# The pooling scores of an audio tower, written by four column groups of the TensorE array

## The chip, the cores and the metric

The kernel runs on one core of a Trainium2 chip. The metric is device time in microseconds (us) for one execution of the whole program. TensorE multiplies matrices (its weight loads are listed apart, as PEld), VectorE (DVE) and ScalarE (ACT) do elementwise work and copy results out of PSUM, GpSimd (POOL) does the rest, and SyncE (SP) issues loads. Each engine runs its own list of instructions in order; they meet by counting semaphores.

## The reference

The input `x` has 64 clips of 125 frames with 256 features. Two layers follow a pooling stage. Only the pooling is touched here. It puts frames into windows of eight (the last one padded with zeros), scores each frame against the keys with four query heads, takes a softmax over the eight frames of a window, and sums the values with these weights, averaged over the heads:

```python
def _L0_tok_ref(x, q, Wk, Wv):
    B, T, Dm = x.shape
    W = FACTOR                                    # 8
    xw = x.reshape(B, T2, W, Dm)                  # after the padding
    k = jnp.einsum('btwd,ed->btwe', xw, Wk)
    v = jnp.einsum('btwd,ed->btwe', xw, Wv)
    attn = jnp.einsum('hd,btwd->bhtw', q, k) / np.sqrt(Dm).astype(np.float32)
    w = jax.nn.softmax(attn, axis=-1)
    out = jnp.einsum('bhtw,btwd->bhtd', w, v).mean(axis=1)
    return out
```

That makes 64 x 16 = 1024 tokens of 256 features. After them come an attention block, a mixture of experts, a gated attention with a state-space scan, and a second attention with a mixture of experts, each added to its input.

## The kernel before

The tokens stand in `T` = 8 tiles of 128. A tile of the input holds 128 windows of 8 frames, 1 MB, in `frames` (part of `big`). The queries are multiplied into the key weights once (`qk`, 256 features by 4 heads, in two blocks of 128 features), so the scores of a frame are one product of its features with `qk`. The value weights are applied after the pooling.

The loop at L671 is written out by hand with `T + 2` turns, and each engine has its own list for it. In turn i TensorE does, in this order:

1. L679: sixteen transposes of the frames of tile i (8 frames by 2 blocks of features) into PSUM banks 0 to 3. ScalarE copies them out in four pieces to `xwT` (L986, semaphore `xw_copied`).
2. L685: two transposes of the pooled rows of tile i-2, after VectorE's last sum of that tile (`tok_pooled`).
3. L693: the back-transposes of the scores of tile i-1, after ScalarE has copied these scores to `scoresT` (L997, `tok_scores_copied`). The result, windows on partitions, stands in bank 4.
4. L703, recorded under the helper's line L388: the scores of tile i, in banks 6 and 7, after `xw_copied`.
5. L711, also under L388: the pooled rows of tile i-2 times the value weights, into the other half of bank 4; ScalarE copies them to `h` (L1001).

VectorE works tile by tile: L1551 and L1552 take the maximum over the frames and subtract it, ScalarE does the exponential (L994), L1568 to L1572 make one weight per frame, L1580 to L1588 sum the eight frames with these weights. L1211 takes the statistics of finished rows in between. ScalarE's list holds, in a turn: L986 (four copies), L990 (the pooled rows' transposes), L994, L997, L1001.

A matmul of 32-bit floats is two passes, thus two records each in the trace; a transpose is one.

Of the kernel before, what the change touches and what calls it, by code (L numbers as in the profile page):

```python
# [21 lines left out]
P = 128  # L22
D = 256
KD = D // P
CLIPS, FRAMES, WIN = 64, 125, 8
# [5 lines left out]
POOL_HEADS = 4  # L31
# [43 lines left out]
def tower(nc, x, tok_w, l0_w, ga_w, l1_w, rows_w, moe0_gu, moe0_dn, moe1_up, moe1_dn, out, sorted_x, slot_home, token_y):  # L75
    token_x = [a[0:TOK] for a in sorted_x]
    ctx = ExitStack()
    with ctx:
        def sb(name, cols, rows=P, dt=F32):
            return ctx.enter_context(nc.sbuf_tensor(name, [rows, cols], dt))  # L80
# [13 lines left out]
        fm = sb("fm", 8 * TOK)  # L94
# [8 lines left out]
        tmx = sb("tmx", 2 * POOL_HEADS)  # L103
        tsum = sb("tsum", 2 * POOL_HEADS)
        wbar = sb("wbar", 2 * WIN)
        qk = sb("qk", KD * POOL_HEADS)
        lg = sb("lg", T * E)
        top = sb("top", T * 8)
        idx = sb("idx", T * 8, dt=U32)
# [69 lines left out]
        qk_bias = sb("qk_bias", 2 * KD + 2 * KD)  # L179
        xwT = fm[:, 0:4096].rearrange("p (b w n) -> p b w n", b=2, w=2 * WIN)  # L180
        plT = fm[:, 4096:4608].rearrange("p (b k n) -> p b k n", b=2, k=KD)
        scoresT = fm[0:POOL_HEADS, 5120:5120 + WIN * P]
        pool_odd = fm[:, 6144:6144 + D]
        pooled = fm[:, 4608:5120].rearrange("p (b d) -> p b d", b=2)
        scan4 = fm[:, :].rearrange("p (a k n) -> p a k n", a=4, k=KD)
# [200 lines left out]
        def _(pe):  # L386
            def mm(o, a, b, start, stop_, **kw):
                return nc.tensor.matmul(o, a, b, start=start, stop=stop_, **kw)  # L388
# [282 lines left out]
            for i in range(T + 2):  # L671
                if i < T:
                    pe.wait_ge(x_in[i], 16)
                    for b in range(4):
                        if i >= 1:
                            pe.wait_ge(xw_copied, 4 * (i - 1) + b + 1)
                        for c in range(4):
                            w, k = 2 * b + c // 2, c % 2
                            last = nc.tensor.transpose(ps[:, b, P * c:P * c + P], frames[:, i, w, P * k:P * k + P], ident)  # L679
                        last.then_inc(xw_turned, 1)  # L680
                if i >= 2:
                    t = i - 2
                    pe.wait_ge(tok_pooled, t + 1)
                    for k in range(KD):
                        last = nc.tensor.transpose(ps[:, 5, P * k:P * k + P], pooled[:, t % 2, P * k:P * k + P], ident)  # L685
                    last.then_inc(pool_turned, 1)
                if 1 <= i <= T:

                    pe.wait_ge(tok_scores_copied, i)
                    if i >= 3:  # L690
                        pe.wait_ge(h_ready, i - 2)
                    for w in range(WIN):
                        last = nc.tensor.transpose(ps[:, 4, POOL_HEADS * w:POOL_HEADS * w + POOL_HEADS], scoresT[:, P * w:P * w + P],  # L693
                                                   ident[0:POOL_HEADS, 0:POOL_HEADS])
                    last.then_inc(tok_turned, 1)
                if i < T:
                    if i == 0:
                        pe.wait_ge(qk_ready, 1)
                    pe.wait_ge(xw_copied, 4 * (i + 1))
                    xw = xwT[:, i % 2].rearrange("p (w k) n -> p w k n", k=KD)  # L700
                    for half in range(2):
                        for k in range(KD):
                            last = mm(ps[0:POOL_HEADS, 6 + half, :].rearrange("p (w n) -> p w n", n=P), qk[:, POOL_HEADS * k:POOL_HEADS * k + POOL_HEADS],  # L703
                                      xw[:, 4 * half:4 * half + 4, k, :], k == 0, k == 1)
                    last.then_inc(tok_scored, 1)
                if i >= 2:
                    t = i - 2
                    pe.wait_ge(pool_copied, t + 1)
                    pe.wait_ge(tok_shift, min(T, t + 2))
                    for k in range(KD):  # L710
                        last = mm(ps[:, 4, D:2 * D], plT[:, t % 2, k, :], wv[:, k, :], k == 0, k == 1)  # L711
                    last.then_inc(tok_out, 1)
# [145 lines left out]
        def _(act):  # L858
# [123 lines left out]
            for i in range(T + 2):  # L982
# [11 lines left out]
                    nc.scalar.activation(a, a, ACT.Exp, scale=1.0 / 16).then_inc(tok_exp, 1)  # L994
                if i < T:
                    act.wait_ge(tok_scored, i + 1)
                    nc.scalar.copy(scoresT, ps[0:POOL_HEADS, 6:8, :].rearrange("p b n -> p (b n)")).then_inc(tok_scores_copied, 1)  # L997
                if i >= 2:
                    t = i - 2
                    act.wait_ge(tok_out, t + 1)  # L1000
# [194 lines left out]
        def _(dve):  # L1195
# [344 lines left out]
                                       ident.rearrange("p (h c) -> p h c", c=32)[:, :, 0:HD].unsqueeze(1).to_broadcast([P, 2, G, HD])))  # L1540
            link(nc.vector.tensor_reduce(half_sums, ident.rearrange("p (h e c) -> p h e c", e=2, c=HD), AX.X, ALU.add))
            nc.vector.tensor_reduce(kmask[:, :], half_sums.rearrange("p h e -> p e h"), AX.X, ALU.add).then_inc(masks_ready, 1)
            nc.vector.tensor_copy(qk[:, :], ps[:, 7, 0:KD * POOL_HEADS]).then_inc(qk_ready, 1)
            for i in range(T + 2):
                if i < T:
                    t = i
                    a = tsc[:, 32 * (t % 2):32 * (t % 2) + 32].rearrange("p (w h) -> p w h", w=WIN)
                    s = ps[:, 4, 0:32].rearrange("p (w h) -> p w h", w=WIN)
                    mx = tmx[:, 4 * (t % 2):4 * (t % 2) + 4]
                    dve.wait_ge(tok_turned, t + 1)  # L1550
                    link(nc.vector.tensor_reduce(mx, s.rearrange("p w h -> p h w"), AX.X, ALU.max))  # L1551
                    nc.vector.tensor_tensor(a, s, mx.unsqueeze(1).to_broadcast([P, WIN, POOL_HEADS]), ALU.subtract).then_inc(tok_shift, 1)  # L1552
# [347 lines left out]
```

## Time and profile before

| what | value |
|---|---|
| median of 3 runs | 986.51 us (984.93 to 986.52) |
| the profiled execution | 982.75 us |
| its span, first to last instruction | 980.9 us |
| TensorE busy over the span | 839.4 us (86%) |
| VectorE, ScalarE, GpSimd busy | 480.1, 340.4, 245.2 us |
| mean granted TensorE clock | 0.928 of full |

The profile shows one execution. Its page cuts the span into 40 slices of about 24.5 us and gives the busy share in tenths. The rows in order of time give a start and a busy time, engine, line, operation, output and inputs, the shape, the count, and in brackets the idle time of the engine just before, with what ended it. The pooling stage is the first 74 us, three slices.

### The profile page before, as it was taken

The numbers are of one execution on the slowest core, as the hardware profiler recorded it, in microseconds if no ns is written. First come the engines' busy times: TensorE is split into PE (matmuls) and PEld (weight loads), VectorE is DVE, ScalarE is ACT, GpSimd is POOL, SyncE is SP. The second block draws the span as 40 slices with busy tenths as digits, with TensorE's granted clock in tenths as the row PEclk, the third lists the DMA queues.
The fourth block names the chain that finished last, engine by engine and source line by source line (L and its number), as shares of the span: only waits on it lengthen the run. The fifth ranks groups of instructions, "written<-read, shape, count | busy, mean of one in ns | idle before, by whom it ended". The sixth has DMA issues, their size and how long they took to land. (4 is left out here: it accounts for less than half of the span.)

```text
span 980.9 us, 15220 instructions
## 1 busy us (share of the span) xinstructions
PE 839.4 (86%) x5084; PEld 512.2 (52%) x5091; DVE 480.1 (49%) x1049; ACT 340.4 (35%) x711; POOL 245.2 (25%) x216
## 2 busy tenths in 40 slices
PE   7988858799999999996857687897976499999994
PEld 4545535466666666664523232465555266667773
DVE  2674896422222222225799999126586422222224
ACT  3543311222222222220466566355321233333340
POOL 0005430111112111101066667005241122222210
PEclk9998976999999999999779999998996699999997
DMA  9406000002252344004600000000001146211104
GB/s 388 200 0 258 4 23 22 22 21 107 90 176 98 141 169 150 21 11 169 257 0 1 0 1 1 1 0 1 2 3 45 59 159 236 88 32 37 32 22 139
DMA packets 18253, 78.11 MB, mean 80 GB/s; under 512 B 2432, under 2 KB 9600, under 8 KB 12704
## 3 DMA queue, kind: packets, MB, share of 16 engines
q1 hardware_dynamic: 13792, 65.44, 18.1%
q0 software_dynamic: 4416, 12.06, 3.8%
q8 instruction: 30, 0.49, 0.2%
q14 instruction: 15, 0.12, 0.0%
HBM read 68.32 MB, written 9.18 MB: 79 GB/s over the span
## 5 line engine op out<-in xcount | busy, mean ns | idle before, releaser
L388 PE MATMUL ps<-big 128*128 (+1 forms) x554 | 248.2, 597 | 5.3 <-ACT big L927 3.9
L388 PE MATMUL ps<-big,fm 128*128 x736 | 166.7, 379 | 1.4 <-ACT fm L946 0.8
L388 PEld LDWEIGHTS ps<-big 128*128 128x128 f32 x554 | 102.4, 192 | 119.8 <-issue 119.8
L388 PEld LDWEIGHTS ps<-big,fm 128*128 128x128 f32 x736 | 136.2, 190 | 18.5 <-issue 1.9
L1154 POOL DMA_INDIRECT token_y<-rows,dest x46 | 45.5, 990 | 351.3 <-DVE rows L1473 351.3
L951 ACT ACTIVATE fm<-ps,eb_now 128x128 f32<-128x128 f32 x184 | 52.6, 370 | 114.0 <-PE ps L604 114.0
L1178 POOL TENSOR_TENSOR fm<-rows,big 128x1024 f32<-128x1024 f32 x32 | 76.0, 2377 | 61.5 <-DVE fm L1689 27.9
L1461 DVE TENSOR_SCALAR big<-ps 128x512 f32<-128x512 f32 x46 | 31.8, 692 | 114.4 <-PE ps L388 114.4
L939 ACT ACTIVATE big<-big 128x512 f32<-128x512 f32 x46 | 29.0, 629 | 151.7 <-DVE big L1461 151.7
L1473 DVE COPY rows<-ps 128x256 f32<-128x256 f32 x46 | 19.5, 425 | 125.3 <-PE ps L388 125.3
L1689 DVE TENSOR_TENSOR_SCAN fm<-ps,fm 128x512 f32<-128x512 f32 x64 | 74.8, 1210 | 3.4 <-ACT ps L1051 0.6
L1468 DVE COPY big<-ps 128x512 f32<-128x512 f32 x46 | 31.8, 692 | 72.1 <-PE ps L388 72.1
L388 PE MATMUL ps<-xd_parts,sel 128*128 128x512 bf16 x122 | 35.1, 404 | 34.8 <-DVE fm L1696 29.0
L1141 POOL DMA_INDIRECT big<-sorted_x,source x46 | 44.9, 976 | 72.5 <-DVE source L1404 42.4
L388 PE MATMUL ps<-fm,tok_c 128*128 128x512 f32 x128 | 62.2, 611 | 0.0
L604 PEld LDWEIGHTS ps<-tok_c,big 128*128 128x128 f32 x368 | 45.9, 141 | 30.8 <-issue 19.0
L604 PE MATMUL ps<-tok_c,big 128*128 128x128 f32 x368 | 55.3, 273 | 1.6 <-DVE big L1466 1.5
L1466 DVE TENSOR_TENSOR big<-big,ps 128x512 f32<-128x512 f32 x46 | 31.7, 689 | 32.8 <-ACT big L939 32.8
L1109 POOL TENSOR_TENSOR rs<-ve,neghalf 128x2 f32<-128x2 f32 (+2 forms) x15 | 16.8, 1119 | 118.4 <-DVE ve L1221 90.9
L388 PEld LDWEIGHTS ps<-xd_parts,sel 128*128 128x128 bf16 x128 | 10.3, 100 | 68.4 <-DVE fm L1696 52.0
L1041 ACT COPY big<-ps 128x1024 f32<-128x1024 f32 x31 | 31.4, 1012 | 42.1 <-PE ps L388 42.1
L927 ACT ACTIVATE big<-ps,l_c 128x128 f32<-128x128 f32 x92 | 37.6, 469 | 19.7 <-PE ps L575 19.7
(227 smaller groups left out, 1129.3 us busy)
## 6 DMA issues: line engine op xcount, KB each, us to landing
big<-moe_gu SPq DMA_DIRECT2D x8, 2048.0 KB, 7.8
big<-moe_dn SPq DMA_DIRECT2D x16, 1024.0 KB, 5.2
big<-x SPq DMA_DIRECT2D x8, 1024.0 KB, 13.1
big<-moe_up SPq DMA_DIRECT2D x8, 1024.0 KB, 5.0
fm<-token_y SPq DMA_DIRECT2D x8, 512.0 KB, 5.5
l_c<-l_w SPq DMA_DIRECT2D x1, 3106.0 KB, 26.6
sorted_x<-rows SPq DMA_DIRECT2D x4, 512.0 KB, 2.9
ga_c<-ga_w SPq DMA_DIRECT2D x1, 1912.5 KB, 32.1
```

The lines of the kernel that those rows point to most:

```text
L388: return nc.tensor.matmul(o, a, b, start=start, stop=stop_, **kw)
L604: last = nc.tensor.transpose(ps[:, 4 + j, P * i:P * i + P], hid[:, j, P * i:P * i + P], ident)
L927: last = nc.scalar.activation(xgT[:, b, k, :], ps[:, 6, P * k:P * k + P], ACT.Identity, scale=g[:, k:k + 1], bias=shift[:, k:k + 1])
L951: last = nc.scalar.activation(hidT[:, b, 4 * j + i, :], ps[:, 4 + j, P * i:P * i + P], ACT.Gelu_apprx_tanh, bias=eb_now[:, b * FB + 4 * j ...
L1041: nc.scalar.copy(b_all[i % 2], ps[:, B_ALL:B_ALL + 2, :].rearrange("p b n -> p (b n)")).then_inc(b_copied, 1)
L1141: pool.indirect_dma_start(xg_now[:, s % 2], None, token_x[n], bass.IndirectOffsetOnAxis(source[:, s:s + 1], 0)).then_inc(xg_in[s % 2], 16)
L1154: pool.indirect_dma_start(token_y[n], bass.IndirectOffsetOnAxis(dest[:, s:s + 1], 0), y_now[:, s % 2], None).then_inc(y_out[s % 2], 16)
L1178: nc.gpsimd.tensor_tensor(dBu[:, i % 2, :], dtu[:, i // NS, :], b_all[i % 2], ALU.mult).then_inc(b_used, 1)
L1461: nc.vector.tensor_scalar(gclip[:, j], ps[:, j, :], -10.0, 10.0, ALU.max, ALU.min).then_inc(moe["clipped"], 1)
L1466: nc.vector.tensor_tensor(hid[:, j], gact[:, j], ps[:, 2 + j, :], ALU.mult).then_inc(moe["hid_ready"], 1)
L1468: nc.vector.tensor_copy(hid[:, j], ps[:, j, :]).then_inc(moe["hid_ready"], 1)
L1689: nc.vector.tensor_tensor_scan(hs[:, i % 2, tok], ps[:, DECAY + half, :], dBu[:, i % 2, tok], 0.0, ALU.mult, ALU.add).then_inc(scanned, 1)
```

## The change

The scores are computed in another layout. The 8 frames of a window are dealt to four column groups of the array, frames j and 4 + j to group j. For this `qk` is widened from 4 to 32 columns per block, with zeros in the 28 new ones, so that a group's output fills 32 partitions. A score matmul streams 2 frames (256 columns) in place of 4 (512); there are 8 of them per tile, not 4, and the output fills 128 partitions by 256 columns of bank 6, where it filled 4 partitions by 1024 columns of banks 6 and 7. ScalarE copies 128x256, and two transposes of 128x128 turn the scores back in place of eight of 4x128. Window-major scores now stand 32 columns apart per frame. VectorE fills `qk` with zeros before it copies the queries in.

```diff
-        qk = sb("qk", KD * POOL_HEADS)
+        qk = sb("qk", KD * 32)
-        scoresT = fm[0:POOL_HEADS, 5120:5120 + WIN * P]
+        scoresT = fm[:, 5120:5376]
...
-                    for w in range(WIN):
-                        last = nc.tensor.transpose(ps[:, 4, POOL_HEADS * w:POOL_HEADS * w + POOL_HEADS], scoresT[:, P * w:P * w + P],
-                                                   ident[0:POOL_HEADS, 0:POOL_HEADS])
+                    for w in range(2):
+                        last = nc.tensor.transpose(ps[:, 4, P * w:P * w + P], scoresT[:, P * w:P * w + P], ident)
                     last.then_inc(tok_turned, 1)
...
-                    xw = xwT[:, i % 2].rearrange("p (w k) n -> p w k n", k=KD)
-                    for half in range(2):
-                        for k in range(KD):
-                            last = mm(ps[0:POOL_HEADS, 6 + half, :].rearrange("p (w n) -> p w n", n=P), qk[:, POOL_HEADS * k:POOL_HEADS * k + POOL_HEADS],
-                                      xw[:, 4 * half:4 * half + 4, k, :], k == 0, k == 1)
+                    xw = xwT[:, i % 2].rearrange("p (a j k) n -> p a j k n", a=2, k=KD)
+                    for k in range(KD):
+                        for j in range(4):
+                            last = mm(ps[32 * j:32 * j + 32, 6, 0:D].rearrange("p (a n) -> p a n", n=P), qk[:, 32 * k:32 * k + 32],
+                                      xw[:, :, j, k, :], k == 0, k == 1)
                     last.then_inc(tok_scored, 1)
...
-                    nc.scalar.copy(scoresT, ps[0:POOL_HEADS, 6:8, :].rearrange("p b n -> p (b n)")).then_inc(tok_scores_copied, 1)
+                    nc.scalar.copy(scoresT, ps[:, 6, 0:D]).then_inc(tok_scores_copied, 1)
...
-            nc.vector.tensor_copy(qk[:, :], ps[:, 7, 0:KD * POOL_HEADS]).then_inc(qk_ready, 1)
+            link(nc.vector.memset(qk[:, :], 0.0))
+            nc.vector.tensor_copy(qk[:, :].rearrange("p (k c) -> p k c", k=KD)[:, :, 0:POOL_HEADS],
+                                  ps[:, 7, 0:KD * POOL_HEADS].rearrange("p (k c) -> p k c", k=KD)).then_inc(qk_ready, 1)
...
-                    s = ps[:, 4, 0:32].rearrange("p (w h) -> p w h", w=WIN)
+                    s = ps[:, 4, 0:D].rearrange("p (w h) -> p w h", w=WIN)[:, :, 0:POOL_HEADS]
```

The list of TensorE in turn 2 of the loop, before the change (frames' transposes, pooled rows, back-transposes, scores, value weights; the shape is the output's):

```order
L679 MATMUL ps<-tok_c,big 128x128 x16
L685 MATMUL ps<-tok_c,fm 128x128 x2
L693 MATMUL ps<-tok_c,fm 128x4 x8
L388 MATMUL ps<-fm,qk 4x512 x4
L388 MATMUL ps<-tok_c,fm 128x256 x2
```

and the same turn of the changed kernel:

```order
L679 MATMUL ps<-tok_c,big 128x128 x16
L685 MATMUL ps<-tok_c,fm 128x128 x2
L693 MATMUL ps<-tok_c,fm 128x128 x2
L388 MATMUL ps<-fm,qk 32x256 x8
L388 MATMUL ps<-tok_c,fm 128x256 x2
```

Nothing changes its place; two of the five groups change their shape and count. ScalarE's list keeps its order too. VectorE's list at the start of the program, ahead of tile 0, before the change:

```order
L1537 SCALAR_TENSOR_TENSOR lows<-tok_c 128x128
L1539 COPY rows<-tok_c 128x128
L1541 TENSOR_REDUCE smx<-tok_c 128x8
L1542 TENSOR_REDUCE kmask<-smx 128x2
L1543 COPY qk<-ps 128x8
L1551 TENSOR_REDUCE tmx<-ps 128x4
```

and of the changed kernel, whose lines are one lower up to here:

```order
L1536 SCALAR_TENSOR_TENSOR lows<-tok_c 128x128
L1538 COPY rows<-tok_c 128x128
L1540 TENSOR_REDUCE smx<-tok_c 128x8
L1541 TENSOR_REDUCE kmask<-smx 128x2
L1542 MEMSET qk 128x64
L1543 COPY qk<-ps 128x2x4
L1552 TENSOR_REDUCE tmx<-ps 128x4
```

One instruction is new, the zero fill, and the copy of the queries now writes two pieces of four columns.

## Rows read from the trace of the kernel before

**Rows 1.** The page's slices: TensorE's busy tenths, and its granted clock in tenths.
```profile
PE 7988858799999999996857687897976499999994
PEclk9998976999999999999779999998996699999997
```

**Rows 2.** Busy time in one stretch: start:end length, PE, PEld, DVE, ACT, POOL, PEclk, DMA.
```profile
43.24:50.48 7.24, 7.21 (x39) 3.88 (x38) 4.86 (x17) 3.94 (x8) 0.00 (x0) 1.00 0.01 2
```

**Rows 3.** In order of time, one tile on TensorE: start, busy us, what, shape, count.
```profile
46.00 0.38 PE L685 MATMUL ps<-tok_c,fm 128*128 128x128 f32 x2
46.31 0.66 PE L693 MATMUL ps<-tok_c,fm 4*128 4x4 f32 x8
47.00 3.60 PE L388 MATMUL ps<-fm,qk 128*4 128x512 f32 x8
...
51.49 1.91 PE L679 MATMUL ps<-tok_c,big 128*128 128x128 f32 x16
```

**Rows 4.** The same tile on ScalarE and VectorE.
```profile
46.81 0.41 ACT L990 COPY fm<-ps 128x256 f32<-128x256 f32 x1
47.01 0.19 DVE L1551 TENSOR_REDUCE tmx<-ps 128x4 f32<-128x32 f32 x1 [2.17 <-PE ps L693]
...
50.63 1.00 ACT L997 COPY fm<-ps 4x1024 f32<-4x1024 f32 x1 [2.94 <-PE ps L388]
51.65 0.43 DVE L1588 TENSOR_TENSOR fm<-fm 128x256 f32<-128x256 f32 x1
```

**Rows 5.** Grouped lines of the stage: count, busy us, mean ns, idle before, releaser.
```profile
L388 PE MATMUL ps<-fm,qk 128*4 128x512 f32 x64 | 28.8, 592 | 1.7 <-ACT fm L986 1.6
...
L1551 DVE TENSOR_REDUCE tmx<-ps 128x4 f32<-128x32 f32 x8 | 1.5, 192 | 23.1 <-PE ps L693 23.1
```

**Rows 6.** The start of the stage in order of time.
```profile
12.10 3.59 PE L388 MATMUL ps<-fm,qk 128*4 128x512 f32 x8 [0.77 <-ACT fm L986]
15.62 1.97 PE L679 MATMUL ps<-tok_c,big 128*128 128x128 f32 x16
16.64 2.00 ACT L986 COPY fm<-ps 128x512 f32<-128x512 f32 x4
18.21 0.19 DVE L1551 TENSOR_REDUCE tmx<-ps 128x4 f32<-128x32 f32 x1 [9.68 <-PE ps L693]
```

**Rows 7.** Further waits of VectorE, and the last tiles, in order of time.
```profile
25.03 0.19 DVE L1551 TENSOR_REDUCE tmx<-ps 128x4 f32<-128x32 f32 x1 [1.75 <-PE ps L693]
...
32.53 0.19 DVE L1551 TENSOR_REDUCE tmx<-ps 128x4 f32<-128x32 f32 x1 [2.45 <-PE ps L693]
...
61.48 0.19 DVE L1551 TENSOR_REDUCE tmx<-ps 128x4 f32<-128x32 f32 x1 [1.62 <-PE ps L693]
...
67.36 0.42 DVE L1588 TENSOR_TENSOR fm<-fm 128x256 f32<-128x256 f32 x1
67.83 0.44 PE L685 MATMUL ps<-tok_c,fm 128*128 128x128 f32 x2 [1.71 <-DVE fm L1588]
...
68.89 0.19 DVE L1551 TENSOR_REDUCE tmx<-ps 128x4 f32<-128x32 f32 x1 [1.11 <-PE ps L693]
```

**Rows 8.** A load of the scores' query columns; matmuls in 32x32 tiles (attention).
```profile
19.12 0.09 PEld L388 LDWEIGHTS ps<-fm,qk 128*4 128x4 f32 x1 [0.34 <-issue]
...
92.36 0.45 PE L388 MATMUL ps<-fm 32*32 32x64 f32 x32
```

**Rows 9.** Busy time and granted clock of three stretches, columns as in rows 2.
```profile
65.00:69.40 4.40, 2.15 (x15) 1.44 (x14) 3.22 (x10) 1.80 (x4) 0.00 (x0) 0.96 0.00 0
69.40:71.60 2.20, 2.04 (x4) 1.17 (x4) 2.06 (x9) 0.24 (x2) 0.00 (x0) 0.50 0.00 0
...
168.40:171.80 3.40, 1.54 (x18) 0.53 (x16) 3.37 (x5) 0.13 (x1) 0.00 (x0) 1.00 0.00 0
```

**Rows 10.** The page: GB/s in 40 slices; issue of the stage's last weights.
```profile
GB/s 388 200 0 258 4 23 22 22 21 107 90 176 98 141 169 150 21 11 169 257 0 1 0 1 1 1 0 1 2 3 45 59 159 236 88 32 37 32 22 139
...
ga_c<-ga_w SPq DMA_DIRECT2D x1, 1912.5 KB, 32.1
```

## The prediction

> **What bounds the kernel now.** I read the slices of the page first, then the busy times of three stretches of one length, then the order of time in the pooling stage tile by tile, then the grouped lines. The change touches this stage alone, the first 74 us of 981. The slices show TensorE busy for seven to nine tenths of it, with the clock nearly whole [rows 1]. A stretch as long as one tile's period, 7.24 us, shows who is the bound: TensorE 7.21 us busy, VectorE 4.86, ScalarE 3.94 [rows 2]. The reader is to see that nothing but TensorE is full; two more such stretches read alike.
>
> In the order of time one tile goes round so [rows 3]: the two transposes of the pooled rows at 46.00, the eight back-transposes of the scores at 46.31, the score matmuls at 47.00, and the transposes of the next tile at 51.49. Half of the period are the score matmuls: eight records (four matmuls, two passes each) in 3.60 us. The last 0.17 us is a tail that the next work covers, so the array streams for 8 x 0.427 = 3.41 us (3.60 less the 0.592 of the last record [rows 5], over the seven starts before it, is 0.43 us for 512 columns, 0.427 before rounding).
>
> VectorE's work on a tile runs from 47.01 to 51.65 + 0.43 = 52.08, which is 5.07 us, and it waits 2.17 us for the back-transposes ahead of a tile [rows 4]; the two make the period of 7.24. The grouped lines put all of these waits together: 23.1 us in eight pieces, all released by the back-transposes [rows 5]. Singly they are 9.68 at the start, then 1.75, 2.45, three times 2.17, 1.62 and 1.11 [rows 4, 6, 7]. This sum is the pot from which the change can draw. It isn't the whole of it that can go, since one wait has another cause: the back-transposes of tile t stand on TensorE behind the pooled transposes of tile t-1, which wait for VectorE's last sum. The last tile shows this loop bare, with no frames left to transpose: sum done at 67.36 + 0.42 = 67.78, pooled transposes at 67.83, VectorE back at 68.89, a gap of 1.11 us [rows 7].
>
> The chain of waits does not reach back to this stage, so I argue by the loop. What follows the stage needs its last rows, and no load that it waits for is still under way at 74 us: the weights that are loaded last are issued in the first 7 us and land 32.1 us later [rows 10]. The frames of a tile, 1 MB, take 2.7 us at the 388 GB/s of the first slice [rows 10], less than any period below.
>
> **The change, step by step.** Score matmuls: sixteen records of 256 columns in place of eight of 512. A record alone streams 0.427 / 2 = 0.213 us, so one after the other they cost the same 3.41 us; if the four column groups run together 4 x 0.213 = 0.85 us. The trace has no 128-row tile of 32 columns. The nearest row is the attention's: 32 records of 64 columns in 32x32 tiles took 0.45 us, tail included [rows 8]. One after the other they would stream 32 x 0.053 = 1.71 us. The code puts them on eight tiles, two column groups on each strip of rows, so two streams per row strip are shown and four are not. Bounds: 0.85 us, 1.71 (two at a time), 3.41 (none together). I take 0.85, as the row shows all eight of its tiles together. This saves 2.56 us of TensorE per tile.
>
> Weight loads go from eight to sixteen per tile. A load of the scores' query columns takes 0.09 us and lies inside the streaming of the matmul ahead of it [rows 8, 3]; I cost the added eight at nothing. The Trainium skill says otherwise (TensorE: Matmul & The Clock Gate, Part 3: Packing small matmuls — row/col tiling): a load overlaps a matmul in flight only where the row groups differ, and four column groups share all rows. By it sixteen loads of 0.09 us would add 1.4 us to the 0.85, and the forecast would be 977.3, later by 1.4 us once at the start. The loads that the trace shows inside the streaming share all rows with the matmul ahead of them too, so I stay with nothing.
>
> Back-transposes: eight of 4x128 become two of 128x128. In the bare loop two pooled transposes take 0.44 us, and sixteen in a row 1.91 against 0.38 for two, so each further one costs (1.91 - 0.38) / 14 = 0.109 us [rows 3, 7]. Four in a row then take 0.66 us. Now VectorE resumes 68.89 - 67.83 = 1.06 us after the pooled transposes began, of which 0.04 is the signal. So 1.02 becomes 0.66, and the gap of 1.11 becomes 0.75 us.
>
> Copy of the scores by ScalarE: 128x256 in place of 4x1024, 0.41 for 1.00 us going by the pooled columns' copy of that shape [rows 4]. It stands between the score matmuls and the next back-transposes with over 2 us to spare, so it is worth nothing in the steady loop. The bank it reads is copied before the next scores are written, as before. VectorE reads the turned scores at a stride of 32 elements in place of 4, 32 elements each time. I take 0.19 us as now; no row shows the stride, and double would cost 2 x 0.19 x 8 = 3.0 us, while a gain has no reason. The new zero fill and the widened copy of the query columns fall into VectorE's first wait of 9.68 us, and TensorE asks for them only at 12.10 [rows 6]. That cover is 3 us deep.
>
> What is late next: TensorE needs 7.24 - 2.56 - 0.36 = 4.32 us per tile. VectorE's loop needs 5.07 + 0.75 = 5.82. So VectorE becomes the bound with 1.5 us of slack on TensorE: scores at 1.71 us would leave the period as it is and cost 0.86 us once, at the start. ScalarE has 3.94 - 0.6 = 3.3 us of work per tile.
>
> The start: the scores of tile 0 begin at 12.10 as now. The transposes of tile 1 follow at 15.62 - 2.56 = 13.06, then two back-transposes: eighteen in a row, 17 x 0.109 + 0.27 = 2.13 us, and VectorE begins at 15.23 in place of 18.21, 2.98 us sooner. There ScalarE is late for once: its four copies of tile 1 (2.00 us now [rows 6], a little more when fed one by one) end near 15.87, and the exponential behind them starts 0.19 us later than VectorE would have it.
>
> The sum: start -2.98, late exponential +0.19. The seven gaps between tiles fall from 1.75 + 2.45 + 3 x 2.17 + 1.62 + 1.11 = 13.44 to 7 x 0.75 = 5.25, which is -8.19. Near the end TensorE waits longer for VectorE than now and I expect the lower clock one tile sooner; the four transposes there take about 0.35 us more. Together -10.6 us. The profiled execution took 982.75 us, with a span of 980.9; it would take 972.1. The median of the runs shown is 986.51, 3.8 us over the profiled one, and I forecast against it: **975.9 us**.
>
> **What may go otherwise.**
>
> *The column groups run one after another.* This is also the case that the change doesn't do what it says. Each gap still loses the 0.36 us of the shorter back-transposes: 7 x 0.36 = 2.5. The start wins 18.21 - (15.62 + 2.13 + 0.04) = 0.42. Gain 2.9, so 983.6 us. For it: no row has four streams over the same rows. Against: [rows 8] can't be had without two.
>
> *The clock falls in the new waits of TensorE.* The new loop leaves TensorE idle about 1.5 us in each 5.8. In the last tiles the clock fell to the lower level (0.50, 1.2 GHz) after TensorE had been busy 2.15 of 4.40 us, with one wait of 1.71 us in it [rows 9, 7]. A stretch at 168.4, busy 1.54 us of 3.40, kept the full 2.4 GHz [rows 9]; the new loop is busier than that. At the lower clock TensorE's 4.32 us become up to 8.6, 2.8 over VectorE's loop. If it catches two of the six middle tiles, 5.6 us are lost and the time is 981.5. If it holds from tile 1 to tile 6, 16.8 us go against 10.6 won: **slower**, 992.7. It decides from the fourth tile on. The Trainium skill's passage on clock oscillation (TensorE: Matmul & The Clock Gate, Part 1) warns of just this loop of bursts and waits; here [rows 9] show waits with and without a fall. Against the long form: a TensorE at half speed has no idle time left in this loop.
>
> *The gain is given back later.* All that follows moves 10.6 us forward, and something could wait there for a fixed time. I found no such load. But where the clock falls and rises behind this stage may shift: four records of 512 columns of the first projections after it would lose 4 x 0.43 = 1.7 us at the lower level, and later stages have such drops too [rows 1]. Wholly given back: about 986.
>
> **How the numbers follow.** Forecast case 0.73, with a range of its own of 973 to 979 (two streams at a time 976.8, strided reads 978.9, moved clock drops 1.7 either way; the lowest run shown lies 1.6 below the median). One after another 0.08 (983.6). Clock lost in part 0.08 (981.5). Clock lost throughout 0.05 (992.7). Given back 0.06 (986). Range 972.5 to 982.5: it takes in the first and third and leaves out 0.19. A change of 0.2%, 2 us, is about what a measurement of this kernel can tell from none. Faster 0.73 + 0.08 + 0.08 = 0.89, same 0.06, slower 0.05.
>
> **What the profile of the changed kernel would show.** The score records as sixteen of 256 columns, begun within about 0.9 us; if they begin 0.21 us apart over 3.4 us, the groups ran singly. VectorE's first maximum near 15.2 us, its further ones 5.8 us apart with waits of about 0.75, the sum of these waits down from 23.1 to about 12 us, and its last sum near 63 in place of 74. TensorE then shows waits of 1.3 to 1.6 us for VectorE at the pooled transposes, at a clock of 1.00 up to about 52 us. A period above 6.2 us, a clock of 0.50 among tiles 1 to 5, or a stage that ends early with a span that doesn't follow would make the forecast wrong.

## The result, and the profile after

The changed kernel takes 980.31 us (median of 8 runs, 977.16 to 981.94) against 987.28 us for the kernel before on the same chip (8 runs, 982.53 to 991.77). The ratio is 0.9923, with a 95% interval of 0.9897 to 0.9949: faster by 0.5 to 1.0%. A second set gave 0.9924 (0.9898 to 0.9951). The forecast of 975.9 us lies 4.4 us too low, and its gain of 10.6 us stands against 7.0 us between the medians. The measured time lies in the range given and outside the likeliest case's own range (973 to 979).

The profiled execution took 981.09 us. The page's span and busy times, and the two lines of slices that answer to [rows 1]:

```profile
span 979.2 us, 15259 instructions
PE 826.9 (84%) x5106; PEld 513.5 (52%) x5107; DVE 480.3 (49%) x1050; ACT 336.2 (34%) x711; POOL 244.8 (25%) x216
...
PE   6759668899999999996957787887976499999994
...
PEclk9979957999999999998779999988996699999997
```

TensorE has 12.5 us less to do than the 839.4 before, and the first three slices read 6, 7, 5 where [rows 1] have 7, 9, 8. One tile in order of time, to be read beside [rows 3, 4] (start, busy time, engine, line, tile and shape; in brackets the idle time before and its releaser):

```profile
39.48 0.43 DVE L1589 TENSOR_TENSOR fm<-fm 128x256 f32<-128x256 f32 x1
39.96 0.44 PE L685 MATMUL ps<-tok_c,fm 128*128 128x128 f32 x2 [1.35 <-DVE fm L1589]
40.23 0.38 PE L693 MATMUL ps<-tok_c,fm 128*128 128x128 f32 x2
40.55 1.07 PE L388 MATMUL ps<-fm,qk 128*32 128x256 f32 x16
40.65 0.19 DVE L1552 TENSOR_REDUCE tmx<-ps 128x4 f32<-128x32 f32 x1 [0.75 <-PE ps L693]
...
41.68 0.37 ACT L996 COPY fm<-ps 128x256 f32<-128x256 f32 x1 [0.35 <-PE ps L388]
42.51 1.91 PE L679 MATMUL ps<-tok_c,big 128*128 128x128 f32 x16
...
45.77 0.44 PE L685 MATMUL ps<-tok_c,fm 128*128 128x128 f32 x2 [1.35 <-DVE fm L1589]
```

The score matmuls, 3.60 us in [rows 3], take 1.07. The two pooled transposes now begin 45.77 - 39.96 = 5.81 us after the last ones, where a tile took 7.24. TensorE waits 1.35 us for VectorE's last sum, and VectorE 0.75 us for the back-transposes where it waited 2.17. Three windows, with the columns of [rows 2]: one period of the loop, and the end of the stage.

```profile
40.00:45.82 5.82, 4.47 (x41) 3.33 (x41) 4.86 (x16) 3.40 (x8) 0.00 (x0) 1.00 0.02 4
54.00:59.00 5.00, 0.87 (x4) 0.42 (x3) 4.83 (x16) 0.62 (x2) 0.00 (x0) 0.83 0.00 0
59.00:65.50 6.50, 3.19 (x9) 1.93 (x9) 5.09 (x18) 0.97 (x3) 0.00 (x0) 0.50 0.00 0
```

VectorE is the bound: 4.86 us busy and one wait of 0.75, of 5.82. TensorE, which was full, is busy 4.47. Five of the seven periods are 5.81 to 5.83 us; the last two are 6.38 and 7.50, as VectorE also works on finished rows there. The granted clock stays at 1.00 through the loop and falls to 0.50 at the last tile, where the two transposes need 0.69 us and VectorE's gap is 1.21:

```profile
59.20 0.69 PE L685 MATMUL ps<-tok_c,fm 128*128 128x128 f32 x2 [4.32 <-DVE fm L1589]
...
60.35 0.19 DVE L1552 TENSOR_REDUCE tmx<-ps 128x4 f32<-128x32 f32 x1 [1.21 <-PE ps L693]
...
64.99 0.42 DVE L1589 TENSOR_TENSOR fm<-fm 128x256 f32<-128x256 f32 x1
```

The final add of the last tile, which [rows 4] show as L1588, began at 73.53 us in the profiled execution before, and begins at 64.99 here: 8.5 us sooner. Yet the spans differ by 980.9 - 979.2 = 1.7 us. The profiled execution before is among the fastest of that kernel. So two questions were left: is the stage shorter for the reason forecast, and where do the other microseconds go?

The start answers a part. Here TensorE's records run at about half pace longer than in [rows 6]: sixteen scores in 1.93 us, not 1.07, and sixteen transposes in 3.08, not 1.97.

```profile
12.18 1.93 PE L388 MATMUL ps<-fm,qk 128*32 128x256 f32 x16 [0.77 <-ACT fm L985]
14.04 3.08 PE L679 MATMUL ps<-tok_c,big 128*128 128x128 f32 x16
...
17.38 0.19 DVE L1552 TENSOR_REDUCE tmx<-ps 128x4 f32<-128x32 f32 x1 [8.71 <-PE ps L693]
```

The granted clock is written as 1.00 throughout these first microseconds, so only the durations tell the pace. The runs below show this late start in either kernel.

### The profile page after: what moved, and what is told of

Its sections match the earlier page's. It is cut to its first block and busy times, and to the rows that moved or that the text cites. A ratio compares the mean times of both kernels' runs of the same rounds, so it can differ in the third digit from the quotient of the medians.

```text
span 979.2 us, 15259 instructions
## 1 busy us (share of the span) xinstructions
PE 826.9 (84%) x5106; PEld 513.5 (52%) x5107; DVE 480.3 (49%) x1050; ACT 336.2 (34%) x711; POOL 244.8 (25%) x216
## 5 line engine op out<-in xcount | busy, mean ns | idle before, releaser
L388 PEld LDWEIGHTS ps<-xd_parts,sel 128*128 128x128 bf16 x128 | 10.3, 100 | 69.0 <-DVE fm L1697 52.2
```

## The experiments

### Both kernels again

No edit. The changed kernel once more, and the kernel before twice, since one profiled execution of each can't be compared.

> The changed kernel once more, as the yardstick of the other runs and for a second profile of it. Theory A (the stage ends about 8.5 to 11 us sooner and all of it reaches the end; what lies behind the stage varies by some us from one execution to the next, in either kernel, with where the TensorE clock falls and rises): 7 to 11 us under the kernel before, VectorE's first maximum at 15.2 to 17.4 us depending on when the clock first rises, period 5.82 us, and the stretch from the stage's last sum to the end somewhere in 906 to 914 us. Rival B (part of the gain is given back behind the stage for a reason that lies in the change): 3 to 6 us under the kernel before, and a stretch behind the stage that is as long as in the first profile of the changed kernel, 914 us, within 1 us.

> The kernel before once more, for a second profile. Of four profiles so far with the changed pooling or parts of it, the stretch behind the pooling stage took 914 to 915 us; in the one profile of the kernel before 907 us, in its near twin with one column group 910 us. Theory A (chance of where the clock falls behind the stage, in either kernel): a time near 990 us goes with a stretch of 912 to 914 us and clock drops between 160 and 200 us, a time near 985 with 907 to 910 and none there. Rival B (the change itself makes the rest longer): 907 to 910 us whatever the total, and the total moves with the stage alone.

> The kernel before a third time, for the same question, with the same two expectations: theory A a rest between 907 and 914 us that explains the total, rival B a rest of 907 to 910 us.

Measured: the changed kernel 980.13 us (6 runs, 979.51 to 981.23; the kernel before beside it 990.42, 982.65 to 992.04; ratio 0.9924); the kernel before 991.09 us (profiled span 989.3) and 984.84 (span 983.0). First maximum and final add, the changed kernel's second profile first, then the first of the two profiles of the kernel before:

```profile
15.32 0.19 DVE L1552 TENSOR_REDUCE tmx<-ps 128x4 f32<-128x32 f32 x1 [6.74 <-PE ps L693]
...
62.92 0.42 DVE L1589 TENSOR_TENSOR fm<-fm 128x256 f32<-128x256 f32 x1
```

```profile
20.22 0.19 DVE L1551 TENSOR_REDUCE tmx<-ps 128x4 f32<-128x32 f32 x1 [11.79 <-PE ps L693]
...
75.53 0.42 DVE L1588 TENSOR_TENSOR fm<-fm 128x256 f32<-128x256 f32 x1
```

Either kernel starts in two ways, some 2 us apart. Paired by the same way, the stage is shorter by 73.53 - 62.92 = 10.6 us (short start) and by 75.53 - 64.99 = 10.5 (long start). That is the forecast's 10.6. Behind the stage (from the end of the last weighted sum) the changed kernel's second profile takes 915.2 us and its first 914.2, the kernel before 913.8 and 907.2: this alone doesn't tell the two expectations apart. All profiles stand in one table below.

### One column group

The kernel before, with the padded query columns and the scores as sixteen records of 256 columns, all into the first 32 columns of the array:

```diff
-                    for half in range(2):
+                    for j in range(4):
                         for k in range(KD):
-                            last = mm(ps[0:POOL_HEADS, 6 + half, :]..., qk[:, POOL_HEADS * k:POOL_HEADS * k + POOL_HEADS],
+                            last = mm(ps[0:32, 6 + j // 2, D * (j % 2):D * (j % 2) + D]..., qk[:, 32 * k:32 * k + 32],
```

> The kernel before with the scores as sixteen records of 256 columns and 32 zero-padded query columns, all written by one and the same column group; copy of 4x1024 and eight back-transposes as before. If it is the side-by-side work of four groups that saves the time: sixteen records one after another, 0.21 us apart, 3.4 us per tile, period 7.2 to 7.3 us as before, total within 2 us of the kernel before. If smaller records or the wider output were faster in themselves: a shorter score group and a total below the kernel before by more than 2 us. If the added weight loads were not hidden: 8 x 0.09 = 0.7 us more per tile, 5 to 6 us above the kernel before.

Measured: 988.8 us (12 runs), ratio 1.0006 (0.9981 to 1.003), no change. Its scores and the gap of the next tile:

```profile
49.74 3.64 PE L388 MATMUL ps<-fm,qk 128*32 128x256 f32 x16
```

```profile
57.03 0.19 DVE L1553 TENSOR_REDUCE tmx<-ps 128x4 f32<-128x32 f32 x1 [2.22 <-PE ps L693]
```

Sixteen records in one group take 3.64 us, eight of twice the length 3.60 [rows 3]. So the added weight loads and the padding together cost at most 0.04 us and bring nothing. The same sixteen records in four groups take 1.07. The gain of the scores is that the groups run together.

### The groups in another order

The changed kernel with all four records of a group (two blocks of features, two passes each) behind one another, then the next group:

```diff
-                    for k in range(KD):
-                        for j in range(4):
+                    for j in range(4):
+                        for k in range(KD):
```

> The changed kernel with the two loops around the score matmuls exchanged: all four records of a column group stand together, then those of the next group. If TensorE starts records strictly in the order of the program, a group's second record waits for its first and holds up the next group: the sixteen take up to 3.4 us, TensorE is the bound again at 6.9 us per tile, and the total is 7 to 9 us above the changed kernel. If each group takes its own records whatever stands between: 0.85 us as now, period 5.82, total within 2 us of the changed kernel. In between (records two by two): 1.7 to 1.9 us, hidden by the slack but for the start, total 1 us above.

Measured: 980.47 us (6 runs, 973.99 to 982.12), ratio 0.9905 (0.987 to 0.9939).

```profile
40.93 1.09 PE L388 MATMUL ps<-fm,qk 128*32 128x256 f32 x16
```

```profile
41.04 0.19 DVE L1552 TENSOR_REDUCE tmx<-ps 128x4 f32<-128x32 f32 x1 [0.75 <-PE ps L693]
```

1.09 us for 1.07, and the same gap. A record doesn't have to stand beside one of another group in the program to run with it, at least not over this distance of four records.

### The back-transposes four times

Each pair of back-transposes is done four times over, into the same place:

```diff
-                    for w in range(2):
+                    for w in (0, 1) * 4:
```

> The changed kernel with each pair of back-transposes issued four times (eight transposes of 128x128 in place of two, the same result). If VectorE's loop is the bound and the stage's end sets the program's end: gap between tiles 0.75 + 6 x 0.109 = 1.40 us, period 6.47, the stage 8 x 0.65 = 5.2 us longer and the total 5.2 us above the changed kernel (4 to 6.5). If TensorE's slack of 1.5 us hid such work, or what follows the stage took up the difference: total within 2 us of the changed kernel.

Measured: 983.95 us (12 runs, 979.21 to 987.91), ratio 0.9954 (0.9931 to 0.9977).

```profile
41.62 1.04 PE L693 MATMUL ps<-tok_c,fm 128*128 128x128 f32 x8
```

```profile
42.69 0.19 DVE L1552 TENSOR_REDUCE tmx<-ps 128x4 f32<-128x32 f32 x1 [1.40 <-PE ps L693]
```

Six further transposes lengthen VectorE's gap by 1.40 - 0.75 = 0.65 us, 0.108 each; the forecast had 0.109. So the back-transposes stand on the path of each tile, as the gap of 0.75 claims. Per tile the price is as expected. The stage as a whole grew by more, as the granted clock fell inside the loop, behind a wait of TensorE for VectorE of 2.23 us, and VectorE's next gap is 2.36 us (window and timeline of this kernel):

```profile
20.00:24.00 4.00, 3.04 (x18) 2.27 (x22) 1.27 (x6) 0.60 (x2) 0.00 (x0) 0.64 1.09 453
```

```profile
23.27 0.19 DVE L1552 TENSOR_REDUCE tmx<-ps 128x4 f32<-128x32 f32 x1 [2.36 <-PE ps L693]
```

From the first maximum (15.84) to the final add (70.32) it is 54.5 us, and 47.6 in the changed kernel. Of these 6.9 us, 7 x 0.65 = 4.6 are transposes, and 2.3 come from this fall and from one that comes a tile earlier at the end than in the changed kernel (gaps of 2.12 and 2.49 us). Between medians only 3.8 us arrive, with runs spread over 9 us: what lies behind the stage differs again.

### The back-transposes ahead

The changed kernel, with the back-transposes put ahead of the pooled transposes on TensorE, and on ScalarE the scores' copy and the exponential ahead of the pooled rows' copy:

```diff
+                    if i >= 2:
+                        pe.wait_ge(tok_shift, i - 1)
...
                 if i >= 2:
                     t = i - 2
+                    pe.wait_ge(tok_pooled, t + 1)
+                    for k in range(KD):
+                        last = nc.tensor.transpose(ps[:, 5, P * k:P * k + P], pooled[:, t % 2, P * k:P * k + P], ident)
+                    last.then_inc(pool_turned, 1)
```

> The changed kernel with TensorE's list in another order: the back-transposes of tile t ahead of the pooled transposes of tile t-1 and the score matmuls between them (with a wait for VectorE's subtraction of the tile before, as the bank is single), and ScalarE's list with the copy of the scores and the exponential ahead of the copy of the pooled columns. If the gap of 0.75 us between VectorE's tiles is the price of the loop through TensorE: gaps near 0.05 us, period 5.1 us, stage 7 x 0.7 + 0.45 = 5.3 us shorter, total 4 to 6 us below the changed kernel. If TensorE or ScalarE then set the pace (4.3 us of TensorE plus waits for the pooled transposes): period 5.4 us or more and a gain under 3 us.

Measured: 976.58 us (4 runs, 976.01 to 977.0), ratio 0.9869 (0.9845 to 0.9893). VectorE's maximum, the copy of the scores on ScalarE, and VectorE's next wait:

```profile
39.66 0.18 DVE L1550 TENSOR_REDUCE tmx<-ps 128x4 f32<-128x32 f32 x1
...
41.05 0.21 DVE L1567 TENSOR_REDUCE tsum<-tsc 128x4 f32<-128x32 f32 x1 [0.65 <-ACT tsc L992]
```

```profile
40.52 0.37 ACT L988 COPY fm<-ps 128x256 f32<-128x256 f32 x1 [1.19 <-PE ps L388]
40.79 0.23 ACT L992 ACTIVATE tsc<-tsc 128x32 f32<-128x32 f32 x1
```

The gap ahead of the maximum is gone (in the third tile 0.49 us are left). Most of it comes back at once as a wait of 0.65 us for the exponential, which stands behind the scores' copy on ScalarE. The period is 5.67 us, not 5.82, and from the first maximum to the last weighted sum it takes 46.2 us for 47.4. So of the 3.6 us between the medians (980.13 and 976.58, from two sets) the loop accounts for about 1.2; the profile is also 3 us shorter at the end of the program, as the table below shows.

### Work for TensorE while it waits for the first load

Three matmuls on constants (a tile that VectorE fills with ones) ahead of the wait for the first weights; TensorE's part of the edit:

```diff
+            pe.wait_ge(warm_ready, 1)
+            for r in range(3):
+                mm(ps[:, 5, :], xd[:, 0:P], xd[:, 0:512], True, True)
             pe.wait_ge(w_tok, 16)
```

> The changed kernel with three matmuls of 128x512 on constants, which write an unused bank, on TensorE while it waits for the first load. If the late first rise of the clock costs time at the start (VectorE's first maximum at 15.3 us where the clock rose at 11.8, at 17.4 to 17.8 where it rose at 16.4 to 17.2): first maximum at 13.5 to 15.3 us in all runs, total 1.5 to 4 us below the changed kernel. If the start is set by the loads or by ScalarE's copies: first maximum no sooner than 15.2 and total within 1 us of the changed kernel's best runs.

Measured: 976.71 us (4 runs), ratio 0.9872 (0.9844 to 0.9901).

```profile
1.42 5.20 PE L389 MATMUL ps<-xd 128*128 128x512 f32 x6 [1.42 <-DVE xd L1539]
...
7.73 1.97 PE L683 MATMUL ps<-tok_c,big 128*128 128x128 f32 x16 [0.32 <-DMA big<-x]
10.62 1.07 PE L389 MATMUL ps<-fm,qk 128*32 128x256 f32 x16 [0.93 <-ACT fm L989]
```

```profile
13.84 0.19 DVE L1557 TENSOR_REDUCE tmx<-ps 128x4 f32<-128x32 f32 x1 [4.93 <-PE ps L697]
```

With work before them the first transposes take 1.97 us, where the changed kernel needs 3.67 for the same sixteen records. VectorE's first maximum comes 1.5 to 3.5 us sooner.

### Work for TensorE in the waits behind the stage

Seven matmuls on constants ahead of TensorE's waits at 155 to 185 us, where the shared expert ends and the experts of layer 0 begin; once in the changed kernel, once in the kernel before:

```diff
+            def keep_busy(bank):
+                mm(ps[:, bank, :], ident, w0["sgu"][:, 0, :], True, True)
...
+                if n == 0:
+                    keep_busy(7)
                 hidden(0, 0, expert_of(0), True)
```

> The changed kernel with seven matmuls of 128x512 on constants, written to unused banks, ahead of TensorE's waits between 155 and 185 us (two in the search for sources, one ahead of the shared expert's second half, four around the first expert step). Theory A (what the changed kernel lost against the forecast is the lower clock at the start of the first experts): no clock drop between 160 and 190 us, the stretch behind the stage 907 to 911 us in place of 914 to 915, total near 975 us, 4 to 6 us below the changed kernel. Rival C (those waits, not the clock, make the stretch long, or the added work costs what the clock gives): stretch 913 us or more, total within 2 us of the changed kernel.

> The kernel before with the same seven matmuls. Theory A: all its runs fall together near the lower end of what the kernel before showed, 983 to 986 us, and the same addition to the changed kernel is 10 to 11 us faster, which is the 10.6 us of the stage undiluted. Rival B (the change itself makes the rest longer): the difference of the two stays at 5 to 8 us.

Measured: the changed kernel with them 974.92 us (5 runs, 974.21 to 976.4), ratio 0.9883 (0.9862 to 0.9904); the kernel before with them 985.53 (6 runs, 983.0 to 987.02), ratio 0.9988 (0.9967 to 1.0008). The difference of the two is 10.6 us by the medians.

In windows, with the columns of [rows 2], the changed kernel as it is, then with the added work:

```profile
163.10:170.00 6.90, 5.66 (x13) 4.54 (x14) 4.37 (x20) 0.74 (x2) 2.13 (x2) 0.51 0.13 38
170.00:183.60 13.60, 9.48 (x32) 4.77 (x30) 4.18 (x8) 3.83 (x8) 1.89 (x2) 1.00 0.06 19
183.60:187.00 3.40, 3.36 (x4) 1.52 (x5) 0.00 (x0) 0.00 (x0) 0.00 (x0) 0.50 0.03 5
```

```profile
163.00:170.00 7.00, 5.50 (x23) 3.73 (x22) 6.02 (x24) 1.78 (x4) 3.08 (x3) 1.00 0.13 37
170.00:183.60 13.60, 13.06 (x38) 6.06 (x38) 2.76 (x4) 3.08 (x6) 0.95 (x1) 1.00 0.07 20
183.60:187.00 3.40, 3.40 (x9) 1.49 (x8) 1.21 (x2) 0.63 (x1) 0.00 (x0) 1.00 0.00 0
```

The third column from the end is the granted clock. It falls to 0.50 twice, first behind a stretch in which TensorE was busy 0.74 of 3.40 us:

```profile
159.70:163.10 3.40, 0.74 (x16) 0.53 (x16) 3.40 (x5) 0.49 (x1) 0.00 (x0) 1.00 0.00 0
```

The shared expert's second half shows a price. It takes 6.48 us in the changed kernel and 3.72 with the added work:

```profile
164.34 6.48 PE L388 MATMUL ps<-l_c,big 128*128 128x256 f32 x16 [1.93 <-DVE big L1444]
```

```profile
164.47 3.72 PE L388 MATMUL ps<-l_c,big 128*128 128x256 f32 x16 [0.97 <-DVE big L1457]
```

The kernel before meets such falls in some executions and not in others. In the profile of 991.09 us, then in that of 984.84:

```profile
177.00:180.40 3.40, 3.40 (x10) 2.74 (x9) 2.68 (x15) 0.00 (x0) 1.84 (x2) 0.57 0.26 75
194.00:200.80 6.80, 6.26 (x8) 2.72 (x9) 0.00 (x0) 0.00 (x0) 0.00 (x0) 0.53 0.01 2
```

```profile
177.00:190.00 13.00, 10.32 (x35) 5.67 (x33) 5.89 (x19) 2.62 (x6) 2.85 (x4) 1.00 0.11 30
190.00:200.00 10.00, 8.40 (x27) 4.30 (x28) 2.13 (x4) 1.85 (x4) 0.00 (x0) 1.00 0.05 15
```

All profiles together, in us, from the ends of four kinds of VectorE records: the first maximum of the pooling, the last of its weighted sums (L1584, or L1583 before), and the first and last clip of the shared expert's hidden values (L1437, or L1438 before), which enclose the work of all experts of layer 0. In brackets stands the mean granted clock of the stretch. The last two kernels are those of the next section.

| kernel, profiled execution | first maximum | from there to the last sum | to the first clip | the experts of layer 0 | from there to the end |
|---|---|---|---|---|---|
| before, 982.75 | 18.4 | 55.1 | 98.1 | 282.0 (1.00) | 527.3 (0.91) |
| before, 984.84 | 20.7 | 55.1 | 98.1 | 281.5 (1.00) | 527.6 (0.91) |
| before, 991.09 | 20.4 | 55.1 | 99.2 | 285.8 (0.98) | 528.7 (0.91) |
| before, one column group | 21.0 | 55.4 | 98.1 | 284.8 (0.99) | 527.6 (0.91) |
| before, busy in the waits | 18.6 | 55.1 | 100.4 | 282.2 (1.00) | 528.9 (0.91) |
| changed, 981.09 | 17.6 | 47.4 | 97.6 | 287.2 (0.98) | 529.4 (0.90) |
| changed, 980.0 | 15.5 | 47.4 | 99.4 | 286.2 (0.99) | 529.6 (0.90) |
| changed, group by group | 18.0 | 47.4 | 100.4 | 287.2 (0.98) | 527.3 (0.91) |
| changed, turned four times | 16.0 | 54.3 | 99.3 | 285.8 (0.98) | 528.6 (0.91) |
| changed, back-transposes ahead | 15.6 | 46.2 | 99.6 | 287.4 (0.98) | 526.3 (0.91) |
| changed, early work | 14.0 | 47.4 | 100.5 | 283.3 (0.99) | 530.7 (0.90) |
| changed, busy in the waits | 17.7 | 47.4 | 97.6 | 281.6 (1.00) | 528.8 (0.91) |
| changed, ahead and early | 14.1 | 42.5 | 99.7 | 281.5 (1.00) | 531.0 (0.90) |
| changed, all | 14.0 | 42.5 | 100.6 | 281.6 (1.00) | 529.5 (0.90) |

The third column is the change: 55.1 to 47.4 between the two kernels as they are. The fifth hides most of it: 282 or 286 us in the kernel before, by execution, and 286 to 287 in both profiles of the changed kernel. The added work brings the changed kernel to 281.6. The last column hides up to 2 us more. Both go with the granted clock, whatever the kernel: the experts take 281.5 to 282.2 us at 1.00, 283.3 to 286.2 at 0.99 and 285.8 to 287.4 at 0.98; what follows takes 526.3 to 528.9 at 0.91 and 529.4 to 531.0 at 0.90.

### The edits put together

The back-transposes ahead (with the exponential ahead of the scores' copy on ScalarE) and the early work; then these with the seven matmuls in the waits. The edits are those above.

> The changed kernel with the back-transposes ahead of the pooled transposes, the exponential now ahead of ScalarE's copy of the scores (in the run before it stood behind and VectorE waited 0.65 us for it in each tile), and the early matmuls on constants. If VectorE alone then sets the pace: period 5.0 to 5.2 us, VectorE's last sum near 56 us (13.8 + 42.3 + small), 6 to 9 us below the changed kernel. If TensorE's chain of score copy, transposes and scores is the next bound: period 5.4 us or more, and a total no more than 4 us below it.

> All three additions together: back-transposes ahead with the exponential first, early matmuls, and the seven matmuls ahead of the waits at the first experts. If the gains are in different places they add up: 5 us for the loop and the start beyond the early matmuls, 3.5 for these, 4 to 5 for the clock at the experts: 967 to 971 us. If the clock behind the stage takes part of it back: 971 to 976 us.

Measured: 972.96 us (4 runs, 970.73 to 974.6), ratio 0.9859 (0.9834 to 0.9884), and 970.55 us (4 runs, 970.09 to 971.62), ratio 0.9838 (0.9815 to 0.986). The last is the fastest here, 16.0 us below the 986.54 of the kernel before beside it. With the early work, the back-transposes ahead and the exponential first:

```profile
34.52 0.19 DVE L1555 TENSOR_REDUCE tmx<-ps 128x4 f32<-128x32 f32 x1 [0.54 <-PE ps L693]
```

```profile
35.09 1.07 PE L389 MATMUL ps<-fm,qk 128*32 128x256 f32 x16 [0.61 <-ACT fm L989]
36.09 0.44 PE L709 MATMUL ps<-tok_c,fm 128*128 128x128 f32 x2
36.99 1.13 PE L389 MATMUL ps<-tok_c,fm 128*128 128x256 f32 x4 [0.46 <-ACT fm L1000]
```

Now VectorE waits 0.54 us for TensorE, and TensorE waits 0.61 and 0.46 us for copies by ScalarE: the period of 5.61 us (34.52 to 40.13) goes by waits of the engines for one another; none is full (VectorE is busy 4.86 us of it, TensorE 4.54). The stage still ends sooner, with its final add at 56.58 us, as the first tiles take 5.0 us.

This kernel has the changed pooling and no added work behind the stage, and still its experts run at the full clock. Their stretch here, then in the changed kernel's first profile:

```profile
156.30:437.80 281.50, 274.64 (x997) 168.97 (x998) 80.91 (x142) 71.65 (x141) 45.19 (x46) 1.00 0.26 89
```

```profile
162.60:449.80 287.20, 279.79 (x997) 171.89 (x998) 80.97 (x142) 71.56 (x141) 45.18 (x46) 0.98 0.26 88
```

So the longer stretch doesn't belong to the changed pooling as such.

## Why the prediction was right or wrong

**What bounds the kernel: right.** TensorE was the one full engine. Its busy time per tile falls from 7.21 to 4.47 us (forecast 4.32), and VectorE sets the period, at the 5.82 us forecast.

**Four groups together: right.** Four records of 256 columns start within 0.02 us and the next four 0.22 us later; all sixteen take 1.07 us with their tail, where the forecast had 0.85 of bare streaming. One group alone takes 3.64. The two streams per row strip that [rows 8] show did not bound it.

**Weight loads at nothing: right.** Sixteen loads lie beside the matmuls in one group (3.64 us for 3.60) and in four. The rule of the Trainium skill that the prediction weighed (TensorE: Matmul & The Clock Gate, Part 3: Packing small matmuls — row/col tiling) lets a load overlap a matmul in flight only where the row groups differ, and would have them wait, since all groups share the rows. The trace doesn't agree: by that rule the scores would take 1.4 us more than 0.85, and they take 1.07.

**Back-transposes, copy, strided read: right.** The gap is 0.75 us, and six further transposes make it 1.40. ScalarE's copy takes 0.37 us for 1.00 (forecast 0.41), VectorE's read at a stride of 32 elements 0.19 as before. The last tile's gap is 1.21; the forecast's 0.75 and 0.35 make 1.10.

**The late exponential: missed, small.** The forecast had 0.19 us for it. VectorE's sum of tile 0 waits 0.30 us for ScalarE in the profile of 980.0 us, and 0.29 in the kernel before, so nothing is added.

**The start: right as a difference.** VectorE's first maximum at 15.32 us in one profile (forecast 15.23), 17.38 in the other. Like for like it is 2.9 us sooner (18.21 to 15.32) and 2.8 (20.22 to 17.38); the forecast had 2.98. That the same kernel starts in two ways was not foreseen, and one profile could not show it.

**The sum of the stage: right.** 2.9 at the start and 55.1 - 47.4 = 7.7 in the seven gaps, where the forecast had 8.19 - 0.35 - 0.19 = 7.65.

**The way to the end: wrong, and this is the step that failed.** "All that follows moves 10.6 us forward" holds only between executions that meet the same clock behind the stage. The prediction named the sign of this itself, a stage that ends early with a span that doesn't follow: 8.5 us against 1.7. It saw that clock drops might shift, but sized that at 1.7 us, from four records of the first projections. The drops that count most lie at the start of the first experts. They make the experts of layer 0 longer by 4 to 6 us. The kernel before meets them in some of its executions, the changed kernel in both profiles. So on average part of the 10.6 us is given back, by the third rival's mechanism, which had a chance of 0.06 and a time of 986, as if wholly or not at all. That the drops are the price is tested by the seven matmuls: they move the changed kernel by 980.3 - 974.9 = 5.4 us, and the experts' stage from 287 to 281.6. The kernel with both other edits, without them, has 281.5 at the full clock.

That 980.31 us still lies in the range given is in part luck: the range reached to 982.5 so as to hold a clock lost inside the loop (981.5), and up to the last tile the clock didn't fall there.

The forecast against the median also rested on three runs. The kernel before spreads over 982.5 to 992.0, and its median was 987.28, 990.42, 988.92 and 986.54 in four sets, so that the gain by medians is 7.0 us in the first set and 10.3 in the second. The ratios, 0.9923 and 0.9924, agree: about 7.5 us in either.

**What stays open.** Why the changed kernel meets the drops in both profiles and the kernel before only at times is not settled. The moment at which the stage ends doesn't decide it alone: with the early work the final add begins at 61.42 us and the experts take 283.3, with the back-transposes ahead it begins at 61.87 and they take 287.4. Two of the six runs with the groups in another order took 974.0 and 975.75 us, which suggests the short form there too; neither is the profiled one. The up to 2 us behind the experts go with the clock in the table, but no run tested them. Nor is the pair with added work a clean comparison piece by piece: the kernel before, so changed, has 100.4 us ahead of the experts for 97.6, and its start was short where the other's was long. Its 10.6 us are the sum of unlike parts.

**The other rivals.** "One after another" is excluded by 1.07 against 3.64 us. "The clock falls in the new waits" did not happen in the loop: the waits of 1.35 us in 5.82 leave the clock at 1.00 up to the last tile. The mechanism is real all the same: with the fourfold back-transposes TensorE's first wait for a last sum of VectorE was 2.23 us, where the changed kernel has 1.58 or 1.69, and there the clock did fall in the loop, at a price of 2.36 - 1.40 = 1.0 us. A slower kernel, as that rival had it, is outside every interval of the changed one.

## What to carry to other kernels

A matmul that fills few of the array's output columns can be dealt to four column groups and then takes about the time of one group's share (3.64 us to 1.07 for fp32), if its output is wanted, or cheaply turned, on all partitions; the gain ends where the next engine's loop begins, so work out that loop's length first. A gain in an early stage moves everything behind it against the clock: look, in several executions, for waits after which the granted clock falls, and treat their price as a part of the range. Where a profile shows an engine idle ahead of heavy TensorE work, a few matmuls on constants are a cheap trial: here the changed kernel's median fell by 3.4 us with three at the start and by 5.4 with seven behind the stage, each against a set of runs taken apart from it.

## What the runs showed of the hardware

- Four column groups of 32 columns over the same 128 rows stream together: sixteen records of 256 fp32 columns in 1.07 us, 3.64 in one group. Dealt round the groups or group by group makes no difference (1.07 and 1.09).
- The first TensorE work of an execution runs at about half pace, 3.67 us for sixteen transposes that later take 1.91 to 1.97, while the granted clock is written as 1.00. After 5.2 us of matmuls on constants the same sixteen take 1.97.
- The moment at which full pace comes differs by some 2 us between executions of one kernel, and with it the first maximum (15.32 or 17.38; 18.21 or 20.22).
- The falls at the start of the experts also differ between executions of one kernel. At a mean granted clock of 1.00 the experts' stretch takes 281.5 to 282.2 us (six profiles), at 0.98 285.8 to 287.4 (five). Seven matmuls of 512 columns in TensorE's waits kept the clock at 1.00 there and narrowed the runs of the changed kernel to 974.2 to 976.4 us.
